# Self-attention's operand loads issued over several tiles instead of at one place

## The edit

The same loads are issued with the same sizes by the same engine. Before, GpSimd waited for the first AC tile of a round and then issued the next round's `kk` and `qu` together, and right behind them `qv`. Now the loop steps through six tiles of a round: at tiles 0 to 2 it issues one load of the next round's `qv` and one of this round's `kk`, at tile 3 two loads of `qu`, at tile 4 the third. At tile 5 it issues one of the three position loads of the next head, in the first three rounds of a head.

```diff
-                for m in range(NH - 1):
-                    pool.wait_ge(s_u, m * TPB + 1)
-                    if m % B == 0 and m // B + 1 < H:
-                        load_positions(m // B + 1)
-                    load(qv, 0, QV, 0, m + 1, s_qv)
-                    pool.wait_ge(s_ac, m * TPB + 1)
-                    load(kk, HALF, KK, 1, m + 1, s_kq)
-                    load(qu, HALF, QU, 0, m + 1, s_kq)
+                for m in range(NH):
+                    h, b = m // B, m % B
+                    for k in range(6):
+                        pool.wait_ge(s_u, m * TPB + k + 1)
+                        if k < NS and m + 1 < NH:
+                            load_queries(m + 1, k)
+                        if m >= 1:
+                            if k < NS:
+                                if k == 0:
+                                    pool.wait_ge(s_ac, (m - 1) * TPB + 1)
+                                load_keys(m, k)
+                            elif k == NS:
+                                load_content_queries(m, 0)
+                                load_content_queries(m, 1)
+                            elif k == NS + 1:
+                                load_content_queries(m, 2)
+                        if k == NS + 2 and b < NS and h + 1 < H:
+                            load_positions(h + 1, b)
```

More of the change, by code:

```diff
@@ L409, in _ @@
                 nc.gpsimd.memset(vh[:, :, :], 0.0).then_inc(s_pad, 1)
[L411 to L416, removed]
-                    h, b = m // B, m % B
-                    for g, term in enumerate(TERMS):
-                        pool.dma_start(dst[row + g * DH:row + (g + 1) * DH, m % 2, 0:L].bitcast(fp32),
-                                       d["qsplit"][operand, term[side], h * DH:(h + 1) * DH, b * L:(b + 1) * L]).then_inc(s, 16)
@@ L422, in _, with load_positions @@
[L422 to L425, removed]
-                for m in range(NH - 1):
-                    pool.wait_ge(s_u, m * TPB + 1)
-                    if m % B == 0 and m // B + 1 < H:
-                        load_positions(m // B + 1)
-                    load(qv, 0, QV, 0, m + 1, s_qv)
-                    pool.wait_ge(s_ac, m * TPB + 1)
-                    load(kk, HALF, KK, 1, m + 1, s_kq)
-                    load(qu, HALF, QU, 0, m + 1, s_kq)
+                def load_positions(h, g):
+                    pool.dma_start(rp[g * DH:(g + 1) * DH, h % 2, :].bitcast(fp32),
+                                   d["rsplit"][TERMS[g][1], h * DH:(h + 1) * DH, :]).then_inc(s_rp, 16)
@@ new lines, in load, with load_queries, load_keys @@
+                def load(dst, row, operand, side, m, g, s):
+                    h, b = m // B, m % B
+                    pool.dma_start(dst[row + g * DH:row + (g + 1) * DH, m % 2, 0:L].bitcast(fp32),
+                                   d["qsplit"][operand, TERMS[g][side], h * DH:(h + 1) * DH,
+                                               b * L:(b + 1) * L]).then_inc(s, 16)
+                def load_queries(m, g):
+                    load(qv, 0, QV, 0, m, g, s_qv)
+                def load_keys(m, g):
+                    load(kk, HALF, KK, 1, m, g, s_kq)
@@ new lines, in load_content_queries @@
+                def load_content_queries(m, g):
+                    load(qu, HALF, QU, 0, m, g, s_kq)
+                for g in range(NS):
+                    load_positions(0, g)
+                for g in range(NS):
+                    load_queries(0, g)
+                for g in range(NS):
+                    load_keys(0, g)
+                for g in range(NS):
+                    load_content_queries(0, g)
+                for m in range(NH):
[16 more added lines that the diff above has]
+                            load_positions(h + 1, b)
```

## The computation

```python
x = x + attn(layernorm(x))                                # B 4, L 1024, D 256, H 16, d_head 16
# attn(w):
q, k, v = (w @ Wq.T, w @ Wk.T, w @ Wv.T)                  # each split into 16 heads of 16
rp = r @ Wr.T                                             # r: sine and cosine of 2L-1 distances
AC = einsum('bhid,bhjd->bhij', q + u_bias, k)
BD = rel_shift(einsum('bhid,hjd->bhij', q + v_bias, rp))  # row i is shifted by i
out = softmax((AC + BD) * scale) @ v
```

## The kernel as it stood

| | before |
|---|---|
| median of the runs | 2503.1 us |
| the profiled execution | 2504.54 us, span 2502.7 us |
| busy: PE, DVE, ACT, POOL | 85%, 75%, 63%, 20% |
| DMA, hardware queue of SyncE | 649.25 MB, 69.1% of 16 engines |
| DMA, software queue of GpSimd | 60.87 MB, 8.4% of 16 engines |
| `ring<-ub`, 512 transfers of 576 KB | 10.0 us from issue to landing (median) |
| `bd<-ring`, 512 transfers of 512 KB | 9.0 us |
| `qv`, `kk`, `qu`, 192 loads of 64 KB each | 6.7, 5.4, 6.2 us |

### One profiled run, no edit

How to read it: one execution, slowest core, us unless ns; L and a number is a source line. 1 busy time by engine, 2 the same in 40 slices (tenths; PEclk the granted TensorE clock), 3 DMA queues, 4 the chain that set the end, 5 groups by cost and what they waited for, 6 DMA issues and landing times. The chain is left out here.

```text
span 2502.7 us, 57145 instructions
## 1 busy us (share of the span) xinstructions
PE 2131.8 (85%) x20980; PEld 1697.0 (68%) x20980; DVE 1874.9 (75%) x3583; ACT 1584.7 (63%) x2307; POOL 499.4 (20%) x820
## 2 busy tenths in 40 slices
PE   6968888888898888888988889898677999788993
PEld 3647767666676666766766766676455777678993
DVE  5538888788887788887887888788886777474564
ACT  2447777677776777777776777677334666434551
POOL 1022121212121121212121112111013000645134
PEclk8969999899998999999998999999888999598996
DMA  7799999999999999999999999999304000315444
GB/s 268 275 304 370 388 372 395 363 380 387 380 373 355 381 392 383 365 395 369 394 380 368 384 377 401 358 388 391 135 1 171 2 0 0 90 58 175 137 159 140
DMA packets 233839, 713.57 MB, mean 285 GB/s; under 512 B 34427, under 2 KB 71791, under 8 KB 232559
## 3 DMA queue, kind: packets, MB, share of 16 engines
q1 hardware_dynamic: 207471, 649.25, 69.1%
q0 software_dynamic: 26112, 60.87, 8.4%
HBM read 345.61 MB, written 364.38 MB: 284 GB/s over the span
## 5 line engine op out<-in xcount | busy, mean ns | idle before, releaser
L554 ACT ACTIVATE ub<-pu 128x1152 f32<-128x1152 f32 x512 | 580.2, 1133 | 417.8 <-DMA ring<-ub 274.9
L587 DVE CUSTOM_DVE_ANT_0 sc<-pa,bd 128x1024 f32<-128x1024 f32 x512 | 626.2, 1223 | 193.0 <-PE pa L473 167.4
L580 DVE COPY pt<-pp 128x512 f32<-128x512 f32 x1024 | 662.7, 685 | 69.1 <-PE pp L511 51.0
L511 PE MATMUL pp<-ident_sb,sc 128*128 128x128 f32 x4096 | 594.8, 291 | 0.9 <-ACT sc L547 0.9
L547 ACT ACTIVATE sc<-sc,mn 128x1024 f32<-128x1024 f32 x512 | 589.0, 1150 | 6.5 <-DVE mn L587 1.2
L511 PEld LDWEIGHTS pp<-ident_sb,sc 128*128 128x128 f32 x4096 | 467.5, 147 | 108.9 <-issue 107.5
L469 PE MATMUL pu<-rp,qv 48*128 48x384 f32 (+2 forms) x1920 | 444.8, 350 | 22.6 <-DMA qv<-qsplit 11.5
L530 PE MATMUL po<-pt,vh 128*32 128x128 f32 x8192 | 344.2, 288 | 98.9 <-DVE pt L580 91.7
L473 PE MATMUL pa<-kk,qu 48*128 48x512 f32 x1024 | 390.1, 462 | 0.0
L530 PEld LDWEIGHTS po<-pt,vh 128*32 128x32 f32 x8192 | 199.6, 112 | 225.6 <-DVE pt L580 196.4
L419 POOL DMA_DIRECT2D kk<-qsplit x192 | 91.9, 484 | 1291.9 <-PE pa L473 1291.5
(11 more groups left out here) (209 smaller groups left out, 2697.9 us busy)
## 6 DMA issues: line engine op xcount, KB each, us to landing
ring<-ub SPq DMA_DIRECT2D x512, 576.0 KB, 10.0
bd<-ring SPq DMA_DIRECT2D x512, 512.0 KB, 9.0
qsplit<-parts SPq DMA_DIRECT2D x48, 512.0 KB, 3.9
qv<-qsplit POOLq DMA_DIRECT2D x192, 64.0 KB, 6.7
kk<-qsplit POOLq DMA_DIRECT2D x192, 64.0 KB, 5.4
qu<-qsplit POOLq DMA_DIRECT2D x192, 64.0 KB, 6.2
xsort<-zeros SPq DMA_DIRECT2D x16, 624.0 KB, 6.9
sorted_x<-xsort SPq DMA_DIRECT2D x78, 128.0 KB, 2.1
```

Source lines behind the costliest of these rows:

```text
L511: last = nc.tensor.transpose(pp[:, c, j * P:(j + 1) * P], sc[:, g % 4, (4 * c + j) * P:(4 * c + j + 1) * P], t.ident[:, :])
L554: nc.scalar.activation(ub[:, g % 4, :].rearrange("p (c n) -> p c n", c=3), pu[:, :, 0:UB], ACT.Copy).then_inc(s_ub, 1)
L580: nc.vector.tensor_copy(pt[:, g % 2, c * 512:(c + 1) * 512], pp[:, c, :]).then_inc(s_pt, 1)
L587: nc.vector.tensor_tensor_reduce(out=sc[:, g % 4, :], in0=pa[:, :], in1=bd[:, g % 4, :], scale=1.0, scalar=3e38, op0=ALU.add, op1=ALU.min, ...
```

## Forecast, written ahead of the run

The prediction took transfers to bound self-attention: of 4.8 us lost per round, 1.7 us stays as load bytes and 40% of the other 3.1 us returns, 1.2 us over 64 rounds, so 2503 - 77 = 2426 us, range 2345 to 2508 us.

## Measured

The edit saved 1.5% of the run time.

The changed kernel takes 2468.9 us (median; 2460.1 to 2473.3) against 2505.3 us for the kernel before on the same chip: a ratio of 0.985, 95% interval 0.981 to 0.989. It is faster by 36 us; the forecast was 77 us.

A forecast was written before the change was run, and what follows sets the result against it.

The forecast's parts named there:

- the transfers bound this stage: Self-attention: ScalarE's wait for ring writes, 4.7 us a round, is the loss, agreeing with a DMA share of 1.02.
- 1.7 us a round is a price of the loads that stays: Self-attention loads: 0.69 MB per round at 414 GB/s cost 1.7 us wherever they stand.
- No new wait for operands: Self-attention: loads have at least three tiles before they are needed, so no new operand wait should appear.
- 4.8 us of each round are lost: Self-attention: a round takes 25.5 us, against 20.7 us for eight tiles when transfers keep up.
- 3.1 us can come back: Self-attention: the part of each round's 4.8 us loss put down to the loads coming together; 40% expected back.
- a tile of 2.59 us: Self-attention: tile pace when transfers keep up, from evictions three tiles apart; eight would take 20.7 us.
- The share of 40%: Self-attention: part of the 3.1 us per round taken as regained, 1.2 us per round, 77 us over 64 rounds.
- fewer eviction buffers run dry: Self-attention evictions: with at most 128 KB beside one tile's ring traffic the queue should grow less; no separate size.
- four of them not covering late writes: Self-attention: four eviction buffers don't cover late writes after bunched loads, so tiles take 3.53 and 4.64 us.
- The slower end: Self-attention: all six tiles with loads stretch to 3.53 us, 51 us more, 2554 us; chance of slower 0.14.
- TensorE running slow after a stall: Self-attention: some of the lost time is PE running slow after a stall, a reason not all returns; no size.

## Afterwards

### Why the prediction was right in direction and wrong in size

**The main cause.** Self-attention waits for its transfers, before and after; loads issued close together slow each other's packets and those of the ring, and the change takes away part of this. With the nine loads at once the stretch from 400 to 1600 us moved 378 GB/s with a DMA share (packet time over the time of the 16 DMA engines) of 1.02, with the change 391 GB/s at 1.03. The mean packet of a `qv`, `kk` or `qu` load fell from 213 to 176 ns, and that of a ring read that starts within 0.1 us of a load's packet from 236 to 194 ns. The time that packets took above their undisturbed 159 to 309 ns falls from kernel to kernel as the tile does: per tile 0.30 us before, where a tile took 3.16 us from the first eviction to the last; 0.25 and 3.11 us with the rows of each load spread over more partitions; 0.20 and 3.07 us with the change; 0.12 and 2.99 us with both. The changed kernel with the order of its loads altered, so that the two of a tile went to the same half of the partitions (0 to 47 or 64 to 111), took 2468.3 us, the change's own time, and with three at a time 2496.1 us, where the kernel before took 2507.7 us: how many are issued together is what counts.

**Right: the transfers bound this stage, and 1.7 us a round is a price of the loads that stays.** Evictions waited 222.0 us for ring writes in that stretch before and 244.7 us after. The changed kernel with the rows of its loads also spread over the partitions took 2422.6 us, and the kernel with the loads of 62 rounds left out 2318.8 us: 1.67 us a round remain. No new wait for operands appeared (11.4 us for `qv` in the whole run, 11.5 before).

**Wrong, and the cause of the size: 4.8 us of each round are lost, so 3.1 us can come back.** The prediction took a tile of 2.59 us, seen three times in a row, for the pace of all eight tiles of a round when the transfers keep up, 20.7 us. The window of just these three tiles in the kernel before (columns: length, busy us of PE, PEld, DVE, ACT and POOL, TensorE's granted clock, DMA share, GB/s) shows what they were:

```profile
1026.90:1034.68 7.78, 7.66 (x95) 6.02 (x95) 6.82 (x13) 7.03 (x10) 4.29 (x9) 1.00 0.93 325
```

TensorE was busy 7.66 of 7.78 us and its results released the evictions: this is the pace of the computing engines while buffers are free. Three tiles write and read 3 x 1.114 MB = 3.34 MB of ring, and 325 GB/s over 7.78 us are 2.53 MB, so they ran ahead of the transfers. Nor do the computing engines keep this pace for a whole round. With the loads of all but two rounds left out no engine waited for a transfer; six of eight tiles then took about 2.6 us, but the two at a round's end, where VectorE takes out its results, took 3.58 and 3.10 us in the round looked at. That made 2.79 us a tile, 22.3 us a round instead of the 20.7 us assumed.

That kernel was 189 us faster, so the bunched loads cost 3.05 us a round, not 4.8, and less the 1.66 us of bytes 1.4 us can come back, 86 us in all. The change got 36 us, 42% of that. The share of 40% in the prediction was a guess and came out close; the 3.1 us that it was taken of is the term that was mis-sized, by more than a factor of two.

**Wrong: fewer eviction buffers run dry, since the loss comes from four of them not covering late writes.** In the changed kernel evictions waited for ring writes 338 times instead of 226 and not less per tile, 0.63 us instead of 0.59, and the kernel is faster all the same, with four buffers as before. With six buffers that wait vanished and the kernel took 2519.0 us, 0.5% more than before. That run does not show that more writes under way are useless: SyncE now waited 811.8 us for ring places to be read back before it could write to them, and by their landing time, 7.3 us instead of 10.0, no more writes were under way than before. So the step failed in its sign, and whether a deeper queue of writes would give anything stays open.

**What makes the packets slow.** With the loads still all at once, but the 16 rows of each on every third of 48 partitions, the kernel took 2483.8 us, 24 us less than before; with the rows read from one contiguous piece of HBM 2503.7 us, a ratio of 0.999. So it matters where a load lands, and not how far apart its rows lie in HBM. On top of the change the spread rows gained 46 us. What slows the packets of a load to neighbouring partitions the runs do not show. Why three loads together are so much worse than two (2496.1 against 2468.3 us) is open. Sharing a half of the partitions is not the reason, as pairs on one half took the change's own time, and nothing else was tried for it.

**The prediction's other points.** The slower end, where every tile with loads takes 3.53 us, did not come: from 400 to 1600 us the mean distance between evictions, by place in the round, is 2.8 to 3.35 us. TensorE running slow after a stall was there: before, its clock fell to 0.67 and 0.50 in the two tiles behind two in which it was busy 2.52 of 3.53 and 2.83 of 4.64 us. The mean clock went from 0.95 to 0.99 with the change, and the eviction's wait for TensorE from 83.7 to 23.7 us. But the clock is not the main cause: the execution with three loads at a time in the changed order had 0.98 and took 2503.2 us, 4.5 us less than before, and spread rows had 0.95 and gained 24 us. What the clock alone gave was not measured.

### What to carry to other kernels

- Before taking a quick tile as the pace that a kernel could keep, compare the bytes moved in that window with the bytes that its tiles need, and count a whole round with its end. Here 2.53 MB against 3.34 MB showed a stretch living on free buffers, and a round with no wait for transfers took 22.3 us, not eight times 2.59. Leaving the disputed transfers out is the surest measure of what they cost.
- A DMA share of 1.02 does not tell by itself that transfers are the bound: it stood in the kernel without the loads too, where nothing waited for them. A wait for a buffer does not tell that buffers are short either: with six instead of four the wait moved to SyncE (811.8 us) and nothing was won. What the packets cost told more. Small loads onto few partitions beside a full stream were better issued one or two at a time, with their rows spread over more partitions: together 84 us of 2506 here.

### What the runs showed of the hardware that was not expected

- Splitting nine loads into threes spaced over a round gave 8 and 12 us in two orders, ones and twos 36 us.
- Spreading the rows of each load over more partitions gave 24 us with all loads together and 46 us on top of the change; the gains did not overlap, they grew.
- With spaced loads and spread rows the stretch from 400 to 1600 us moved 402 GB/s, with TensorE's mean granted clock at 1.00; the kernel without the loads moved the same 402 GB/s from 400 to 1560 us.
